# Projecting the last four key units between the first scores, and loading four groups of operands earlier

### Which function is being tuned?

```python
def layer(x):                                   # x: 2 x 512 x 512, float32; H = 32 heads of 16
    x = x + layernorm(attention(layernorm(x)))
    return x + layernorm(ffn(layernorm(x)))     # ternary weights, 512 -> 2048 -> 512

def attention(x):
    q, k, v = (x @ Wq.T + bq, x @ Wk.T + bk, x @ Wv.T + bv)      # split into heads
    scores = einsum('bhqd,bhkd->bhqk', q, k) / sqrt(16)
    scores = where(causal, scores, -inf)
    return einsum('bhqk,bhkd->bhqd', softmax(scores), v) @ Wo.T + bo
```

### What was edited?

The units of the projection are cut at `EARLY` (20). The key units of the second batch are projected in steps 0 and 1 of the scores, behind pieces 2 and 5, and each takes a place in the turn of the three banks. The third threshold moves with them into step 0. SyncE loads the operands of groups 2 and 3 behind the store of unit 19; before, they were loaded in steps 2 and 3. Its wait for the stores of all units stays between the units' loop and the steps' loop. What is left out below is the move of the loops' bodies into `project`, `high` and `unit_done`, with `proj_bank(n)` for `proj[n % 4][:, :]`.

```diff
+            EARLY = N - KT
+            UNIT_AT = {(0, 2): EARLY, (0, 5): EARLY + 1, (1, 2): EARLY + 2, (1, 5): EARLY + 3}
+
...
                     if 2 <= n < NG + 2 and u < FS:
                         order.append(("exp", n - 2, u))
+                    if (n, u) in UNIT_AT:
+                        order.append(("unit", UNIT_AT[n, u], 0))
             place = {f: i for i, f in enumerate(order)}
...
                 if i == -BANKS:
                     pe.wait_ge(s_xL, TT)
                 elif i < 0:
-                    pe.wait_ge(s_full, NQK - 2 * (-1 - i))
+                    pe.wait_ge(s_full, NQK - KT - 2 * (-1 - i))
                 else:
                     before, bg, bu = order[i]
-                    if before == "max":
+                    if before == "unit":
+                        pe.wait_ge(s_full, unit_place[bg] + 1)
+                    elif before == "max":
                         pe.wait_ge(a_max, FM * bg + bu + 1)
                     else:
                         pe.wait_ge(a_exp, FS * bg + bu + 1)
+
+            def proj_bank(n):
+                return proj[n % 4] if n < EARLY else bank_of("unit", n, 0)[:, 0, :]
...
                         sp.wait_ge(s_parts[0], 32 * 3)
                         load_operands(sp, 0)
                         load_operands(sp, 1)
+                    if n == FIRST_K + 3:
+                        sp.wait_ge(a_kones, 2 * SLOTS)
+
+                        sp.wait_ge(s_parts[1], 32 * 3)
+                        load_operands(sp, 2)
+                        load_operands(sp, 3)
                 for i in range(PB):
                     sp.wait_ge(s_parts[i], 32 * len(range(i, NQK, PB)))
-                sp.wait_ge(a_kones, 2 * SLOTS)
 
 
                 for n in range(NG + 2):
-                    if 2 <= n < NG:
+                    if SLOTS <= n < NG:
 
                         wait(sp, a_s2, FS * (n - SLOTS + 1))
                         load_operands(sp, n)
...
-                for n, (kind, c, b) in enumerate(units):
+                def project(n):
...
+                    if n >= EARLY:
+                        wait_bank(pe, "unit", n, 0)
+                    elif n >= 4:
                         pe.wait_ge(s_v if units[n - 4][0] == "v" else s_full, unit_place[n - 4] + 1)
...
+                for n in range(EARLY):
...
+                    project(n)
...
-                    if n in (8, 14, 22):
-                        threshold_sum((8, 14, 22).index(n))
+                    if n in (8, 14):
+                        threshold_sum((8, 14).index(n))
...
@@ -627,6 +649,10 @@
                             shifted(n - 2, u)
                         if 3 <= n < NG + 3 and u < PVS:
                             products(n - 3, u)
+                        if (n, u) in UNIT_AT:
+                            project(UNIT_AT[n, u])
+                        if n == 0 and u == 5:
+                            threshold_sum(2)
                         if u == 1 and 1 <= n <= NG:
                             pe.wait_ge(s_thr, 3)
                             pe.wait_ge(a_max, FM * n)
...
-                for n in range(1, STEPS):
+                for n in range(STEPS):
                     for u in range(FM):
+                        if (n, u) in UNIT_AT:
+                            high(UNIT_AT[n, u])
...
+                for n in range(EARLY):
+                    unit_done(n)
                     if n == 0:
                         measure(6)
                         measure(7)
@@ -863,8 +901,6 @@
                         unit_of(1)
...
                         threshold(1)
-                    if n == 23:
-                        threshold(2)
...
                             dve.tensor_reduce(maxima[:, :, pairs[0]:pairs[-1] + 1, r],
                                               bank_of("max", n, u)[:, :, 0:len(pairs) * w].rearrange("p a (j t) -> p a j t", j=len(pairs)),
                                               AX.X, ALU.max).then_inc(a_max, 1)
+                        if (n, u) in UNIT_AT:
+                            unit_done(UNIT_AT[n, u])
+                        if n == 0 and u == 5:
```

More of the change, by code:

```diff
@@ L517, in threshold_sum @@
                     pe.matmul(small_sums[:, :], ones[:, :], asum[:, CH * m:CH * m + CH], start=True, stop=True).then_inc(s_abst, 1)
-                turn(0)
-                for n, (kind, c, b) in enumerate(units):
[L521 to L525, removed]
+                def project(n):
+                    kind, c, b = units[n]
                     if kind == "v":
@@ L530, in _ @@
                         pe.wait_ge(s_xL, LT * (b + 1))
-                    if n >= 4:
+                    if n >= EARLY:
+                        wait_bank(pe, "unit", n, 0)
+                    elif n >= 4:
                         pe.wait_ge(s_v if units[n - 4][0] == "v" else s_full, unit_place[n - 4] + 1)
@@ L541, in _ @@
                             if kind == "v":
-                                mm = pe.matmul(proj[n % 4][:, :], xT[:, xp, k, c * P:(c + 1) * P], w_sb[:, slot, wp, k, :],
+                                mm = pe.matmul(proj_bank(n), xT[:, xp, k, c * P:(c + 1) * P], w_sb[:, slot, wp, k, :],
                                                start=first, stop=last)
                             else:
-                                mm = pe.matmul(proj[n % 4][:, :], w_sb[:, slot, wp, k, c * P:(c + 1) * P],
+                                mm = pe.matmul(proj_bank(n), w_sb[:, slot, wp, k, c * P:(c + 1) * P],
                                                xT[:, xp, k, b * L:(b + 1) * L], start=first, stop=last)
                     mm.then_inc(s_proj, 1)
+                turn(0)
+                for n in range(EARLY):
+                    if n == 1:
+                        turn(1)
+                        turn(2)
+                    if n == 2:
+                        turn(3)
+                    project(n)
                     if n == 3:
@@ L690, in _, with high @@
                 abs_sum(2)
[L691 to L700, removed]
+                def high(n):
+                    kind, c, b = units[n]
+                    m = "qk".index(kind)
+                    i = unit_place[n]
+                    act.wait_ge(s_proj, n + 1)
+                    act.wait_ge(s_unit, m + 1)
+                    wait(act, s_parts[i % PB], 32 * (i // PB))
+                    act.activation(parts[:, i % PB, 0, :], proj_bank(n), ACT.Identity,
+                                   bias=bias[:, m, c:c + 1], scale=unit[:, m:m + 1]).then_inc(s_hi, 1)
+                for n in range(EARLY):
+                    if units[n][0] != "v":
+                        high(n)
                     if n in (4, 5):
@@ L826, in _, with unit_done @@
                 dve.tensor_scalar(us_n[:, :], us_n[:, :], -1.0, None, ALU.mult)
-                for n, (kind, c, b) in enumerate(units):
+                def unit_done(n):
+                    kind, c, b = units[n]
                     i = unit_place[n]
@@ L830, in _ @@
                         dve.wait_ge(s_proj, n + 1)
-                        dve.tensor_tensor(v_sb[:, c, :], proj[n % 4][:, :], bv_sb[:, :], ALU.add).then_inc(s_v, 1)
+                        dve.tensor_tensor(v_sb[:, c, :], proj_bank(n), bv_sb[:, :], ALU.add).then_inc(s_v, 1)
                     else:
@@ L837, in _ @@
                         m = "qk".index(kind)
-                        dve.tensor_scalar(full[:, i % RB, :], proj[n % 4][:, :], unit[:, m:m + 1], bias[:, m, c:c + 1],
+                        dve.tensor_scalar(full[:, i % RB, :], proj_bank(n), unit[:, m:m + 1], bias[:, m, c:c + 1],
                                           ALU.mult, ALU.add).then_inc(s_full, 1)
+                for n in range(EARLY):
+                    unit_done(n)
                     if n == 0:
@@ L886, in _ @@
                                               AX.X, ALU.max).then_inc(a_max, 1)
+                        if (n, u) in UNIT_AT:
+                            unit_done(UNIT_AT[n, u])
+                        if n == 0 and u == 5:
+                            threshold(2)
                         if u == 2 and 1 <= n <= NG:
```

### What does the profiler show before the change?

The page is one execution under the profiler, slowest core; times in us unless marked ns, Lnnn a source line. Parts: engine busy times, 40 slices in busy tenths (PEclk is TensorE's granted clock), DMA queues, the critical chain, the costliest instruction groups (busy, mean ns, idle before and its releaser), DMA issues. The chain is left out here.

```text
span 478.7 us, 7508 instructions
## 1 busy us (share of the span) xinstructions
PE 420.3 (88%) x2874; PEld 235.6 (49%) x2874; DVE 295.1 (62%) x536; ACT 225.2 (47%) x285; POOL 167.9 (35%) x181
## 2 busy tenths in 40 slices
PE   1999989768999999999779969899999999999990
PEld 0777868523343434443245434455555545555550
DVE  6684775396788787877115987865554483232246
ACT  3377746106677778777712474322222443222222
POOL 4703398412242333333325193999510100000000
PEclk9999989955899999999889988999999999999996
DMA  8997622722111121210665011233100011000002
GB/s 275 408 422 286 258 99 99 231 67 68 35 51 54 39 66 36 68 35 2 212 211 174 0 45 44 79 100 118 35 0 0 1 48 42 0 1 0 2 0 88
DMA packets 32724, 45.47 MB, mean 95 GB/s; under 512 B 4272, under 2 KB 24752, under 8 KB 30768
## 3 DMA queue, kind: packets, MB, share of 16 engines
q1 hardware_dynamic: 32688, 44.99, 27.6%
HBM read 36.46 MB, written 8.39 MB: 94 GB/s over the span
## 5 line engine op out<-in xcount | busy, mean ns | idle before, releaser
L884 DVE TENSOR_REDUCE mx<-pair 128x2 f32<-128x1024 f32 (+2 forms) x96 | 97.0, 1043 | 23.2 <-PE pair L581 23.2
L725 ACT ACTIVATE raw<-pair,scale_e 128x1024 f32<-128x1024 f32 x80 | 88.8, 1113 | 39.1 <-PE pair L595 39.1
L474 POOL TENSOR_SCALAR_AFFINE_SELECT raw<-raw 128x512 f32<-128x512 f32 x64 | 39.8, 634 | 97.4 <-ACT raw L725 97.4
L1084 PE MATMUL gate_ps<-x2T,gate_t 128*128 128x512 f16 x256 | 62.5, 388 | 1.9 <-ACT x2T L1119 1.9
L1295 DVE SCALAR_TENSOR_TENSOR hid<-up_ps,us_n,silu 128x512 f32<-128x512 f32 x32 | 24.0, 751 | 61.9 <-PE up_ps L1084 61.9
L1084 PE MATMUL up_ps<-x2T,up_t 128*128 128x512 f16 x256 | 60.8, 380 | 0.0
L1061 PE MATMUL down_ps<-w_sb,hidH 128*128 128x512 f32 x128 | 56.3, 440 | 2.9 <-DVE hidL L1298 2.9
L1061 PE MATMUL down_ps<-w_sb,hidL 128*128 128x512 f32 x128 | 51.0, 398 | 0.0
L1170 ACT ACTIVATE hidH<-hid 128x512 fp32r<-128x512 f32 x32 | 20.2, 632 | 65.2 <-DVE hid L1295 65.2
L617 PE MATMUL o_ps<-raw,above 128*32 128x256 f32 (+2 forms) x640 | 49.5, 404 | 1.1 <-POOL raw L474 1.1
L1164 ACT ACTIVATE silu<-gate_ps,gs_n 128x512 f32<-128x512 f32 x32 | 21.9, 685 | 57.4 <-PE gate_ps L1084 57.4
(11 more groups left out here) (126 smaller groups left out, 564.8 us busy)
## 6 DMA issues: line engine op xcount, KB each, us to landing
u_raw<-in_upT SPq DMA_DIRECT2D x16, 256.0 KB, 3.0
d_raw<-in_downT SPq DMA_DIRECT2D x16, 256.0 KB, 2.6
home<-in_upT SPq DMA_DIRECT2D x3, 1024.0 KB, 20.9
home<-in_downT SPq DMA_DIRECT2D x3, 1024.0 KB, 6.7
w_sb<-q_parts SPq DMA_DIRECT2D x32, 96.0 KB, 2.5
w_sb<-k_parts SPq DMA_DIRECT2D x32, 96.0 KB, 2.5
v_sb<-in_x SPq DMA_DIRECT2D x8, 256.0 KB, 6.9
raw<-in_gateT SPq DMA_DIRECT2D x2, 1024.0 KB, 11.9
```

Of the source, the lines that this page charges most:

```text
L474: pool.affine_select(out=tri, in_=tri, compare_op=ALU.is_ge, fill=0.0, base=0, pattern=[[0, GH], [1, P]], channel_multiplier=-1).then_inc( ...
L725: act.activation(probs[:, g % 2, u, :, :], bank_of("exp", g, u)[:, :, :], ACT.Exp, scale=scale_e[:, 0:1]).then_inc(a_exp, 1)
L884: dve.tensor_reduce(maxima[:, :, pairs[0]:pairs[-1] + 1, r], bank_of("max", n, u)[:, :, 0:len(pairs) * w].rearrange("p a (j t) -> p a j t" ...
L1084: mm = pe.matmul(banks[a][:, :], w[:, kt, bass.ds(ht * P, P)], x2T[:, part, kt, b * L:(b + 1) * L], start=kt == 0 and part == 0, stop=kt = ...
```

### What were the times without the change?

| what | value |
|---|---|
| time, median of 3 runs (lowest to highest) | 480.23 us (478.31 to 480.94) |
| the profiled execution's own time; its span | 480.42 us; 478.7 us |
| busy: TensorE, VectorE, ScalarE, GpSimd | 420.3, 295.1, 225.2, 167.9 us |
| granted clock, mean of the span | 0.945 |
| granted clock from 96 to 120 us | 0.50 |
| TensorE busy from 92 to 108 us | 8.75 of 16 us |
| VectorE busy from 92 to 108 us | 13.75 of 16 us |
| DMA engines busy from 88 to 92 us | 0.98 |

### What did the forecast say?

It took TensorE's key projection to bind until 91.0 us, then VectorE's maxima from 95.44 us. Shifted scores starting at 122.5 us, 14 us later, gave 480.2 + 14 = 494 us, range 486 to 501 in 8 of 10 cases.

### Did it help?

Slower: a run takes 3.6% more time than it did.

The changed kernel takes 496.17 us (median of 4 runs, 494.52 to 497.62), the kernel before 480.59 us on the same chip (478.31 to 480.99). The ratio is 1.0359, with a 95% interval from 1.0317 to 1.0400: slower by about 15.6 us.

A forecast was written before the change was run, and what follows sets the result against it.

The forecast's parts named there:

- new wait: Before the shifted scores: SyncE places group 0's rows after all unit stores land; low part 2.9, store 3, rows 4.0 us.
- the length of the two steps: Steps 0 and 1, holding two groups' scores and four units: from 89 us to the last unit's end at 112.5 us.
- half step: In steps 0 and 1: three scores, a unit, its ScalarE and VectorE passes; 5.3 us at full clock, near 8 at half.
- the clock: In the two steps: at half after the idle time, so the first half step takes 8 us, the others 5.3.
- The last unit: At the end of the two steps: the last moved unit was to end at 112.5 us.
- The start: First scores: operands wait for the third key unit's store; start at 89 us instead of 91, TensorE idle 9 us.
- The end: After the first shifted scores (122.5 us, 14 us later): later steps keep their cadence, so the end moves by as much.
- The other side: Last store and rows hide behind the scores, VectorE sets the two steps: 3 us less, 477 us; faster by over 0.5%: 5%.

### Why was the prediction right?

The forecast was 494 us for a measured 496.17 us, in a range from 486 to 501. The order of its delays held: a start that hardly moves, two longer steps, a new wait. One of its steps missed in part, the length of the two steps, where a half step and the clock were mis-sized; and the return of 1.4 us behind them was left out. The last unit ended 3.6 us later than forecast; the new wait was 0.4 us shorter than forecast and the return gave 1.4 us back, so that 494 is only 2.2 us off is in part luck.

**The start.** It was said that taking projection off the front can't bring the scores forward, since the operands wait for the store of the third key unit; they would start at about 89 us after 9 us of idle time. They started at 89.14 us, after 9.40 us. With the operands loaded one unit earlier the idle time fell to 5.9 us and the kernel by 3.7 us. So TensorE gave up 11 us of work in a stretch where it had nothing else to do, and gained 1.8 us. The forecast did not mention that VectorE's maxima would start 5.3 us earlier (90.10 us against 95.44), as unit 23 and its wait for a store no longer stood in front of them; the two steps used that up as well.

**The two steps.** A half step (three scores, a unit, its passes through ScalarE and VectorE) was put at 8 us at the low clock and 5.3 us at the full one, with the last unit ending at 112.5 us. (These terms add up to 112.9; neither 8 nor 5.3 was worked out from rows.) It ended at 116.08 us. From the start of one unit to the start of the next it took 7.70, 6.52 and 7.41 us. Two sizes were wrong. The first is the half step at full clock. The one of 6.52 us also holds the third threshold, which the forecast left out, and a longer first maximum; one without them took 5.82 us at a granted clock of 1.00, in the run with the first group's rows placed earlier (units started at 103.83 and 109.65 us). In the timeline a half step is a chain: the projection (2.96 us), the high part on ScalarE (0.78), the full value on VectorE (0.81), which stands ahead of the next maxima in VectorE's list, and one maximum (0.9), which frees the bank for the next projection; the rest is handing over. The second size is the clock. It came back once the first unit had run without a gap, as forecast, but it did not stay up: the third moved unit took 4.55 us instead of 3.01. VectorE, which had run through its maxima without a break, waited 12.1 us between them for the four units.

**The new wait.** It was said that SyncE places the maxima rows only after all stores have landed, and that the shifted scores start 10 us after the end of the last unit. It was 9.6 us (116.08 to 125.68 us), and TensorE waited 9.17 us there instead of 2.20. With the rows of the first group placed ahead of the last unit's store the kernel took 486.4 us, 2.0% less than the change.

**The end.** It was said that later steps keep their cadence and the end moves with the first shifted scores. These came 17.07 us late, not 14, but 1.4 us of it came back by step 4, where the clock was at half for less of the stretch than before; from there the delay is 15.6 us, in step 16 and at the end of the kernel. Leaving out this return hid part of the miss in the two steps.

**The main cause.** The change moved four units out of the time in which TensorE has to wait for operands anyway, into two steps where each unit becomes a link in the chain of TensorE, ScalarE, VectorE and the banks, and put their stores ahead of the rows on SyncE. It gained 1.8 us at the start of the scores and lost 11.9 us in the two steps and 7.0 us in the wait for the rows. With two of the four units put back in front the kernel took 480.0 us, 1.0035 of the kernel before, against 1.0359 with all four moved. Most of the loss shows as waits for SyncE's transfers: placing the first group's rows earlier takes off 2.0 of the 3.6%, loading the first operands earlier 0.8%; with both the kernel is at 1.0107 (1.0056 to 1.0158). The other part of the change, loading the operands of groups 2 and 3 in the first stage, does nothing that the runs resolve: alone it measured 1.0019 (0.9995 to 1.0042).

**The other side.** The way to a faster kernel was put at 477 us, if the last store and the rows hid behind the scores and VectorE set the two steps. The rows were hidden in one experiment, and VectorE still did not run without a break: it waited 11.6 us for the four units (3.53, 2.28, 1.97 and 3.85).

**What stays open.** How the remaining 1.1% divides between the 5.9 us of idle time in front, the half clock and the turns of unit and maxima was not taken apart. An estimate for the clock: the two moved units that ran partly at half took 4.82 and 4.55 us against 3.0 for the other two, 3.4 us together, of the 11.9 us by which the two steps grew. The chain of a half step is read from the timelines; no run changed the order of VectorE's list. That GpSimd's memsets, which stand ahead of the low part of unit 18 from 80.31 to 82.55 us, hold up the operands is read from the timeline and was not tried.

### What carries over to other kernels?

Gaps on one engine are no room for more work if the work also has to pass through the other engines' lists there: here each unit stood in VectorE's list between two maxima, and VectorE waited 12.1 us for four units. Before work is moved off the front, look at what else holds the next stage's start; here its operands came at 89 us whatever TensorE did, and with two units moved instead of four the kernel was level with the one before to a third of a per cent (1.0035), no faster. And when work moves behind a barrier of an in-order queue (a wait for all stores), everything that stands behind the barrier moves too; read that queue's list against the new order.

### What did the runs show of the hardware?

The granted clock fell inside a stretch in which TensorE was busy for three quarters of the time. In the changed kernel it was 1.00 (2.4 GHz) from 96 to 104 us, with TensorE busy for 2.44 and 3.07 of 4 us, and then fell to a mean of 0.70 from 104 to 108 us with 2.96 of 4 us busy; in the steady stage of the scores (130 to 220 us of the kernel before), with 9.1 to 9.4 of 10 us busy, it stays at 1.00. In the kernel before it stayed at 0.50 (1.2 GHz) from 96 to 120 us. With the first group's rows placed earlier, and the same work up to there, it held 1.00 from 96 to 108 us, with 3.20, 2.03 and 3.61 of 4 us busy, and fell to a mean of 0.75 from 108 to 112 us. So a unit put between the scores was projected at either speed: in the changed kernel the same twelve matmuls took 4.82, 3.01, 4.55 and 2.98 us, in that run 4.32, 3.01, 2.96 and 4.58 us.

A store is not over when it is issued. The last one of the units was issued at 119.42 us, and SyncE, which waited for it, went on at 121.67 us: 2.25 us. The profile has a median of 2.1 to 2.2 us from issue to landing for such stores between 110 and 126 us. The Trainium skill ("DMA: Bandwidth & Descriptors", "Anatomy of one DMA — SWDGE (gpsimd) path") puts the fixed part of a transfer issued by GpSimd at about 2.0 us, most of it the receipt of the write; these were issued by SyncE and took 2.1 to 2.2 us in all, with the moving of their 128 and 256 KB.
